# Filler matmuls from the first projections to the end of the top-k rounds, an earlier broadcast of the first deviation, and GpSimd's powers ahead of the third weight split

## What was changed

Three things change. Seven fillers of 128 columns (`fill`) follow the first projections, two of 512 columns follow the keys, and the three fillers per top-k round now begin with round 2 instead of round 4. The matmul that spreads the first deviation (`ln_spread`) moves ahead of the router's weight sums and behind rounds 2 and 3, where it stood behind rounds 4 and 5. GpSimd computes the two powers before the third weight subtraction (`low_expert(2)`) instead of behind it.

```diff
--- before.py
+++ after.py
@@ -344,6 +344,11 @@
                 for _ in range(n):
                     pe.matmul(b[:, :], ones16[:, :], ones16[:, :].unsqueeze(1).broadcast_to([P, 4, P]), start=True, stop=True)
 
+            def fill(n):
+
+                for _ in range(n):
+                    pe.matmul(bank[7][:, 0:P], ones16[:, :], ones16[:, :], start=True, stop=True)
+
             def norm_mean(n, src, width):
 
                 pe.wait_ge(ln_x, n)
@@ -375,6 +380,7 @@
                 if i == 1:
                     mm.then_inc(proj_k, 1)
                 pe.matmul(bank[4 * i][:, 0:P], wq0, ctx0[halves[0], 1 + i * P:1 + (i + 1) * P], start=True, stop=True).then_inc(proj_q, 1)
+            fill(7)
             for i in range(2):
                 pe.wait_ge(q0_ready, i + 1)
                 if i == 0:
@@ -401,6 +407,7 @@
                 mm.then_inc(kv_mm, 1)
 
             keys()
+            keep_warm(2, bank[7])
             for kt in range(KT):
                 pe.matmul(bank[4][:, 258:259], xT[:, kt, 1:TC], onesD[:, 0:1], start=(kt == 0), stop=(kt == KT - 1))
             pe.wait_ge(sq0_ready, 1)
@@ -409,22 +416,23 @@
             for kt in range(KT):
                 mm = pe.matmul(bank[4][:, 257:258], onesD[:, :], sq0[:, kt, 0:1], start=(kt == 0), stop=(kt == KT - 1))
             mm.then_inc(var0_mm, 1)
+
+            def warm_rounds(first, last, n):
+
+                for r in range(first, last):
+                    pe.wait_ge(top_ready, 2 * r + 1)
+                    keep_warm(n, bank[7])
+
             values_projected()
+            warm_rounds(2, 4, 3)
             pe.wait_ge(in_pack, 16)
+            pe.wait_ge(ln_rstd, 1)
+            pe.matmul(bank[5][:, 0:P], rstd[:, 0:1].broadcast_to([P, P]), ident, start=True, stop=True).then_inc(ln_spread, 1)
             for kt in range(KT):
                 mm = pe.matmul(bank[6][:, 0:NE], onesD[:, :], rwx[:, kt, 0:NE], start=(kt == 0), stop=(kt == KT - 1))
             mm.then_inc(rwsum_mm, 1)
 
-            def warm_rounds(first, last, n):
-
-                for r in range(first, last):
-                    pe.wait_ge(top_ready, 2 * r + 1)
-                    keep_warm(n, bank[7])
-
-            warm_rounds(4, 6, 3)
-            pe.wait_ge(ln_rstd, 1)
-            pe.matmul(bank[5][:, 0:P], rstd[:, 0:1].broadcast_to([P, P]), ident, start=True, stop=True).then_inc(ln_spread, 1)
-            warm_rounds(6, 10, 3)
+            warm_rounds(4, 10, 3)
 
 
             into = [bank[4][:, m * TC:(m + 1) * TC] for m in range(KT)]
@@ -989,8 +997,7 @@
             pool.wait_ge(cen0_ready, 1)
             pool.wait_ge(rs0_ready, 1)
             pool.tensor_tensor(res0[:, :, :], cen0[:, :, :], over(mean0[:, :]), ALU.mult).then_inc(res0_ready, 1)
-            for i in range(1, NSPLIT):
-                low_expert(i)
+            low_expert(1)
 
             def power(n, cols):
                 pool.wait_ge(ln_vare, n)
@@ -999,6 +1006,7 @@
             pool.wait_ge(last_vare, 1)
             pool.tensor_tensor(rstd[:, 1:2], vare[:, 1:2], mhalf[:, 1:2], ALU.pow).then_inc(last_rstd0, 1)
             power(1, 1)
+            low_expert(2)
 
             for e in range(NE + 1):
                 if split(e - 2):
```

More of the change, by code:

```diff
@@ L411, in _ @@
             mm.then_inc(var0_mm, 1)
[L412 to L416, removed]
             def warm_rounds(first, last, n):
@@ L422, in warm_rounds @@
                     keep_warm(n, bank[7])
-            warm_rounds(4, 6, 3)
+            values_projected()
+            warm_rounds(2, 4, 3)
+            pe.wait_ge(in_pack, 16)
             pe.wait_ge(ln_rstd, 1)
             pe.matmul(bank[5][:, 0:P], rstd[:, 0:1].broadcast_to([P, P]), ident, start=True, stop=True).then_inc(ln_spread, 1)
-            warm_rounds(6, 10, 3)
+            for kt in range(KT):
+                mm = pe.matmul(bank[6][:, 0:NE], onesD[:, :], rwx[:, kt, 0:NE], start=(kt == 0), stop=(kt == KT - 1))
+            mm.then_inc(rwsum_mm, 1)
+            warm_rounds(4, 10, 3)
             into = [bank[4][:, m * TC:(m + 1) * TC] for m in range(KT)]
```

## The computation

```python
x = x + L0_xattn(ctx, layernorm(x), Wq, Wk, gamma_raw)   # context: Q, K, sim; top-76 threshold per row
#   A = sigmoid(sim) * (sim >= threshold); A = (A + A.T) / 2
#   result = (1 - gamma) * layernorm(x) + gamma * A
x = x + L0_ffn(layernorm(x), ...)      # 16 experts, all computed; router: top 4 of 16, softmax
#   gate, up = x @ gate_up + b;  out += score * (((up + 1) * gate * sigmoid(1.702 * gate)) @ down + b)
x = x + L1_xattn(layernorm(x), ctx, Wq, Wkv, Wout)       # causal attention, 16 heads of 16
x = x + L1_ffn(layernorm(x), ...)      # last token: agg, then 4 steps of norm, d1, gelu, d2; gated broadcast
```

## Where the time went without the edit

| | before |
|---|---|
| time, median of 3 runs | 120.58 us (120.56 to 121.34) |
| span of the profiled execution, slowest core | 118.8 us |
| spans of the 8 cores | 115.7 to 118.8 us |
| PE busy | 104.6 us (88%) |
| DVE busy | 86.9 us (73%) |
| ACT busy | 63.3 us (53%) |
| POOL busy | 31.5 us (27%) |
| fillers (L345), slowest core | 30, 11.3 us |
| GpSimd's three weight subtractions (L965) | 9.3 us, 3.1 us each |

### One profiled run, no edit

How to read it: one execution, slowest core, us unless ns; L and a number is a source line. 1 busy time by engine, 2 the same in 40 slices (tenths; PEclk the granted TensorE clock), 3 DMA queues, 4 the chain that set the end, 5 groups by cost and what they waited for, 6 DMA issues and landing times.

```text
span 118.8 us, 2996 instructions; the slowest of 8 cores (115.7 to 118.8 us)
## 1 busy us (share of the span) xinstructions
PE 104.6 (88%) x1140; PEld 84.5 (71%) x1140; DVE 86.9 (73%) x317; ACT 63.3 (53%) x150; POOL 31.5 (27%) x50
## 2 busy tenths in 40 slices
PE   6799999976997999999999999999796999769910
PEld 1477753675987999998999998863374899556700
DVE  0189999254975945899999971778999988867361
ACT  4211838990998566886577781114889822111100
POOL 4120687796000224990000000200001101114210
PEclk9999999999999999999999999999999555555555
DMA  3889999999999999872857000000000000000001
GB/s 101 105 243 323 325 285 332 329 352 354 333 328 328 350 332 314 305 178 66 220 169 177 19 0 0 6 0 0 0 0 6 3 6 0 6 0 6 0 0 44
DMA packets 5135, 17.65 MB, mean 149 GB/s; under 512 B 705, under 2 KB 1089, under 8 KB 5122
## 3 DMA queue, kind: packets, MB, share of 16 engines
q1 hardware_dynamic: 5122, 17.47, 47.7%
HBM read 17.34 MB, written 0.13 MB: 147 GB/s over the span
## 4 chain that ended last, share of the span: by engine, by line
PE 56%; DVE 18%; POOL 9%; issue 9%; ACT 4%; POOLq 1%; DVEq 0%
PE bank L491 14%; PE bank L509 8%; POOL slots L965 5%; PE bank L345 4%; DVE mx L1330 4%; PE bank L488 4%; PE bank L623 3%; DVE chain L1165 2%; PE bank L734 2%; PE bank L741 2%; PE bank L395 2%; PE bank L400 2%; PE bank L636 2%; DVE slots L1172 1%; PE bank L682 1%
## 5 line engine op out<-in xcount | busy, mean ns | idle before, releaser
L491 PE MATMUL bank<-xn,slots 128*128 128x129 f32 x192 | 23.7, 276 | 0.5 <-DVE xn L1096 0.3
L491 PEld LDWEIGHTS bank<-xn,slots 128*128 128x128 f32 x192 | 22.4, 191 | 0.8 <-issue 0.8
L345 PE MATMUL bank<-ones 128*128 128x512 f16 x30 | 11.3, 525 | 1.2 <-POOL mhalf L948 1.2
L509 PE MATMUL bank<-h,slots 128*128 128x129 f32 x88 | 11.4, 276 | 0.0
L509 PEld LDWEIGHTS bank<-h,slots 128*128 128x128 f32 x88 | 10.5, 191 | 0.0
L835 ACT ACTIVATE g<-bank,gb 128x129 f32<-128x129 f32 x24 | 7.4, 360 | 5.4 <-PE bank L491 5.4
L1165 DVE SCALAR_TENSOR_TENSOR chain<-stage,chain 128x512 f16<-128x512 f32 x13 | 9.4, 749 | 0.6 <-ACT chain L872 0.6
L965 POOL TENSOR_TENSOR slots<-slots 128x1536 f16<-128x1536 f32 x3 | 9.3, 3103 | 1.6 <-ACT slots L788 1.6
L1022 POOL TENSOR_TENSOR crstd<-cvar,mhalf 128x1 f32<-128x1 f32 x5 | 2.7, 547 | 25.7 <-DVE cvar L1267 25.7
L1145 DVE TENSOR_SCALAR u<-bank,ub 128x129 f32<-128x129 f32 x24 | 7.2, 343 | 3.0 <-PE bank L491 3.0
L872 ACT ACTIVATE chain<-stage 128x512 f16<-128x512 f32 x13 | 7.8, 619 | 2.7 <-DMA stage<-in_chain 2.7
(11 more groups left out here) (292 smaller groups left out, 229.2 us busy)
## 6 DMA issues: line engine op xcount, KB each, us to landing
slots<-in_experts SPq DMA_DIRECT2D x16, 768.0 KB, 18.7
stage<-in_chain SPq DMA_DIRECT2D x13, 256.0 KB, 3.7
pack<-in_pack SPq DMA_DIRECT2D x1, 605.0 KB, 8.4
late<-in_late SPq DMA_DIRECT2D x1, 256.0 KB
ctx<-in_ctx SPq DMA_DIRECT2D x1, 192.5 KB, 2.4
xT<-in_xT SPq DMA_DIRECT2D x1, 129.0 KB, 2.4
wkv<-in_wkv SPq DMA_DIRECT2D x1, 128.0 KB, 3.5
out_x<-slots SPq DMA_DIRECT2D x1, 128.0 KB, 1.7
```

The source lines that it names most:

```text
L345: pe.matmul(b[:, :], ones16[:, :], ones16[:, :].unsqueeze(1).broadcast_to([P, 4, P]), start=True, stop=True)
L491: mm = pe.matmul(o, w32(e, which, kt, m), x[:, kt, :], start=(kt == 0), stop=(kt == KT - 1))
L509: mm = pe.matmul(o, w32(e, 2, kt, m), h[e % RING][:, kt, :], start=False, stop=(last and m == kt == KT - 1))
```

## Measured

The kernel now needs 1.3% more time.

The kernel after the change took 122.68 us as the median of four executions (121.85, 122.42, 122.94 and 130.33 us), against 120.60 us before (120.56 to 121.34). Without that execution the median is 122.42 us and the ratio 1.013, with a 95% interval of 1.009 to 1.018: slower beyond the noise, but by less than the 2% from which a change counts as slower, so that the class is "same". In this kernel line 973 is GpSimd's weight subtraction (965 before), line 1004 the power (997), line 1121 the logits of the own tokens (1113) and line 1104 the write of `xn` (1096).

A forecast was written before the change was run, and what follows sets the result against it. The slowest core sets the time: 115.9 - 0.5 + 0.6 = 116.0 us of span, plus 1.8 us measured beyond the span, gives 117.8, taken as 118.2 since not every core may speed up; range 117.0 to 120.3.

The forecast's parts named there:

- the step that failed: GpSimd's third subtraction, 3.1 us, moves from before the powers and ends near 29 us, ahead of expert 4 at 36.
- The step on the clock: Fillers behind the projections lift core 2's group's clock at about 8 us, leaving its top-k start 0.6 us behind core 0.
- the span predicted: Slowest core: core 0's 115.9 us, less 0.5 for one power, plus 0.6 for the later top-k start: 116.0 us.
- The counter-case named: Clock stays low; extra fillers put some 4 us before the adjacency product, earlier powers return 1: 122 us; slower 0.06.

## Looking back

### Why the prediction was wrong

The prediction was 118.2 us, 2.4 us faster; measured were 122.68 us, 2.1 us slower than before (122.42 us and 1.8 us without the one execution of 130.33 us).

- **The main cause is the third weight subtraction, moved to run beside VectorE's logits.** This is the step that failed: the prediction took GpSimd's 3.1 us from in front of its powers and let them run behind at no cost, as the subtraction would end near 29 us, ahead of its use by expert 4 at 36. It asked who waits for the subtraction and not whom it holds. Those powers did end earlier, at 27.08 us on the slowest core against 28.66 before. But the subtraction starts right behind them, at the moment when the powers release VectorE's next instruction, a `scalar_tensor_tensor` of 128 x 16 with both tensor inputs in SBUF. It took 3.05 us instead of 0.24, on all eight cores, and the write of `xn` stands behind it in program order. With the powers put back behind the subtraction and everything else of the change kept, the instruction took 0.24 us and the kernel 119.36 us (118.65 without its highest execution), at least 3.1 us less than the 122.42 us with the change. With that reordering alone in the old kernel, it took 3.05 us again, on all eight cores.
- **It is the path to SBUF, not a semaphore.** With one of the two inputs moved to PSUM the same instruction took 0.23 us at the same distance behind the subtraction's start, and the next one with two SBUF inputs took 1.70 us instead of 0.19. The Trainium skill, in "SBUF — State Buffer", section "Who interferes with whom", says that a VectorE instruction with two SBUF inputs contends with a GpSimd instruction that reads SBUF, and that the one issued second is fully blocked until the first is done; these runs agree, with 3.05 us against 0.24. By that rule the prediction could have been turned round ahead of time: 2.8 us of hold on an instruction of the critical path.
- **The old order was no oversight.** Before the change the same subtraction ran from 24.5 to 27.6 us on the slowest core, beside seven VectorE instructions of 0.16 to 0.42 us, none of them longer for it: each of them reads at least one operand from PSUM. On a core that was fast early, with the fillers in place, both subtractions even end before the variance is known, near 24.4 us, and an earlier power has nothing to gain.
- **The step on the clock was right in kind and incomplete.** The prediction had the fillers lift the clock by about 8 us on the cores that used to stay at 1.2 GHz. After the change seven of eight cores were at 2.4 GHz by then, against four; one stayed slow until 17 us, and two were back at 1.2 GHz from about 10 to 17 us. Over the profiled executions of all kernels here it was 40 of 48 cores with the fillers and 7 of 16 without, but only four of eight in the one with the powers put back. In the best execution of that kernel no core passed 116.3 us, the span predicted was 116.0, and the time was 118.46 us; its others took up to 120.81 us. So the forecast time was nearly reached, by luck of the execution and only with the third subtraction back ahead of the powers, which is the wait that the prediction wanted to save. How much of the gain comes from the fillers and how much from the earlier broadcast was not tested.
- **A second loss was not in the sum at all.** While VectorE was held, TensorE had almost nothing to do (0.2 us busy of 2.0), its granted clock fell to 0.50, and the 16 matmuls of expert 1 took 3.59 us instead of 2.02 on the slowest core, and 3.11 to 3.64 us on six of the eight. Eleven fillers put into that gap, with the hold left in, brought the kernel to 121.31 us: 1.1 to 1.4 us of the loss were the clock.
- **The counter-case named was the wrong one.** It had fillers queue up on TensorE and delay the adjacency products by some 4 us. Those products began at 21.76 us on the slowest core, and at 22.00 before; the fillers held them by some 0.6 us. The case is real on a small scale: with one input of the held instruction in PSUM, one core stayed at 1.2 GHz until about 20 us, began them at 23.17 us and was the slowest of its execution. The 122 us that it gave are near the measured time by accident, and they do not follow from its terms either: 4 us of fillers less 1 us given back, on the 120.6 us of before, make 123.6. (Its 4 us also need the seven short fillers at their 128 columns, about 0.1 us each, and not at the 512 that it names.)
- **No simple place was found for the subtraction.** Started behind the low parts of `xn` the kernel took 124.07 us, as the score selection was held for 2.75 us; started behind the scores it took 123.3 us or more, as a `tensor_scalar` from SBUF to SBUF of 128 x 129 was held for 3.13 us. The Trainium skill, in "SBUF — State Buffer", section "Who interferes with whom", says that `tensor_scalar` can enter a mode that takes the ports shared with GpSimd; the trace agrees in that this one was held. The same line, reading from PSUM, took 0.34 us each time, but never while the subtraction ran, so these rows do not show that PSUM would free it. Whether a split of the subtraction into short pieces would do was not tried.

### What to carry to other kernels

When a long GpSimd instruction on SBUF is moved, list the VectorE instructions that it will now run beside, and look at where their inputs lie: with two tensors in SBUF, or as a long `tensor_scalar` from SBUF to SBUF, they waited here for the end of the GpSimd instruction that had started before them (3.05 us of its 3.09). A freed wait is worth its length only if what takes its place holds nobody; an engine that is off the critical path can hold one that is on it. And a stall of another engine that leaves TensorE idle can be paid twice, in its own length and in the clock afterwards (here 1.1 to 1.4 us), so that fillers belong into such gaps first.

### What the hardware showed that was not expected

- A VectorE instruction of 16 elements per partition can take 3.05 us; the row shows it as busy, not as waiting, so the idle times and the waits of the page hide it. A mean of one far above that of its twin (3.05 against 0.23 us) is the sign.
- A scalar operand that lies in SBUF as one value per partition does not count as an input for this: the instruction with one tensor in PSUM, one in SBUF and its scalar in SBUF took 0.23 us beside GpSimd.
- Nor was every `tensor_scalar` from SBUF to SBUF held. Before the change two of them of 128 x 1 ran at 24.07 us on the slowest core, in the midst of two subtractions from 21.44 to 27.61, and took 0.33 us together, as they do with no subtraction beside them (core 3 after the change).
- The granted clock reads 1.00 at the start of the trace although the first five fillers of 512 columns take 2.31 us (0.46 us each, core 2 before the change), where eleven in the gap of the hold, at the high clock, take 2.54 us (0.23 us each). Only the duration of a matmul tells the clock before the first change on record.
